# Level 2 of a four-level model on 8 cores: the side attention's steps halved on TensorE and dealt out by hand

### Which function is being tuned?

```python
xn = _layernorm(x, axis=-1)
x = x + _L2_attn_ref(xn, ...) + _L2_ffn_ref(xn, ...)

def _L2_attn_ref(x, Wc_down, Wq_up, Wkv_up, Wc_proj):   # 16 heads of 8, one shared key and value
    latent = x @ Wc_down
    q = (latent @ Wq_up).reshape(Bsz, Tlen, N_HEAD, HEAD_DIM)
    kv = latent @ Wkv_up
    k, v = (kv[..., :HEAD_DIM], kv[..., HEAD_DIM:])
    att = jnp.einsum('bthd,bsd->bhts', q, k) * scale
    att = jnp.where(causal[None, None], att, -jnp.inf)
    att = jax.nn.softmax(att, axis=-1)
    y = jnp.einsum('bhts,bsd->bthd', att, v).reshape(Bsz, Tlen, C)
    return y @ Wc_proj

def attn_layer(x, Wqkv, qs, ksc, Wo):      # in the stack
    q, k, v = jnp.split(x @ Wqkv, 3, -1)
    q, k = rotary(l2norm(q) * qs), rotary(l2norm(k) * ksc)
    return local_attention(q, k, v) @ Wo
def ffn_layer(x, g, bln, W1, b1, W2, b2):
    a, gate = jnp.split((layernorm(x) * g + bln) @ W1 + b1, 2, -1)
    return a * gelu(gate) @ W2 + b2
for i in range(DEPTH):
    x = attn_layer(shift_tokens(x), ...) + x
    x = ffn_layer(shift_tokens(x), ...) + x
```

### Which lines change?

Two things change. The ticks of `TWO_UNITS` are cut at other places; the order of the stack's own work is the same on TensorE and on ScalarE. The side attention's steps no longer come by a rate: `dealt` gives to each step two places. On TensorE the product of a `score`, `turned` or `weigh` step is split in two halves (other products come whole at the first place), the first after one tick and the second after a later one; on the other engines a step comes at its second place (two ticks later for a `turned` step that falls in ticks 6 or 7). Five steps go in the first round, three in each of rounds 1 to 4, two in each of rounds 5 to 11, and six in the drain. The number of instructions and their sizes stay as they were.

```diff
--- before.py
+++ after.py
@@ -513,35 +513,35 @@
 
 
 TWO_UNITS = (
-    {"tensor": "weigh:pa q:a probs:pb k:a weigh:pb turn_out:pa",
-     "scalar": "square_q:a exps:pb square_k:a keep_out:pa keep_v:a square_q:b unit_scale:a",
-     "vector": "rotate_q:a rotate_k:a",
+    {"tensor": "weigh:pa q:a",
+     "scalar": "square_q:a",
+     "vector": "rotate_q:a",
      "gpsimd": "add_k:a add_q:a unit_q:a"},
-    {"tensor": "",
-     "scalar": "keep_out:pb",
+    {"tensor": "probs:pb k:a weigh:pb turn_out:pa",
+     "scalar": "exps:pb square_k:a keep_out:pa",
+     "vector": "rotate_k:a",
+     "gpsimd": ""},
+    {"tensor": "v:a q:b turn_out:pb",
+     "scalar": "keep_v:a square_q:b unit_scale:a keep_out:pb",
      "vector": "normal:pb norms_q:a norms_k:a rotate_q:b refine:a norms_k:b",
      "gpsimd": "add_q:b"},
-    {"tensor": "v:a q:b",
-     "scalar": "square_k:b",
-     "vector": "",
-     "gpsimd": ""},
-    {"tensor": "turn_out:pb k:b v:b out:p turn_q:a centre:p",
-     "scalar": "keep_v:b keep_q:a norm_square:p",
+    {"tensor": "k:b v:b out:p turn_q:a",
+     "scalar": "square_k:b keep_v:b keep_q:a",
      "vector": "rotate_k:b after_attention:p",
      "gpsimd": "unit_k:a add_k:b"},
-    {"tensor": "turn_k:a var:p",
-     "scalar": "unit_scale:b keep_k:a norm_scale:p",
+    {"tensor": "centre:p turn_k:a var:p",
+     "scalar": "norm_square:p unit_scale:b keep_k:a norm_scale:p",
      "vector": "norms_q:b",
      "gpsimd": ""},
-    {"tensor": "",
+    {"tensor": "scores:a",
      "scalar": "",
      "vector": "refine:b norm:p",
      "gpsimd": "unit_q:b"},
-    {"tensor": "",
+    {"tensor": "turn_q:b",
      "scalar": "gelu_set:p keep_q:b keep_k:b gelu:p",
      "vector": "",
      "gpsimd": "unit_k:b"},
-    {"tensor": "scores:a turn_q:b gate:p turn_k:b up:p scores:b probs:a",
+    {"tensor": "gate:p turn_k:b up:p scores:b probs:a",
      "scalar": "",
      "vector": "less_top:a hidden:p",
      "gpsimd": ""},
@@ -1297,25 +1297,25 @@
-                interleave(tensor(pe), beside["tensor"](pe), beside["pace"])
+                interleave(tensor(pe), beside["tensor"](pe), beside["pace"]["tensor"])
...
-                interleave(vector(dve), beside["vector"](dve), beside["pace"])
+                interleave(vector(dve), beside["vector"](dve), beside["pace"]["vector"])
...
@@ -1766,7 +1766,7 @@
             "Z2": z_second, "R": result, "UW": u_and_w, "read": new_values, "step": state, "project": project}))
 
     return {"tensor": tensor, "vector": vector, "gpsimd": gpsimd, "scalar": scalar,
-            "pace": paced(4, 1, 42, 1.55), "done": (sem("kept"), len(steps))}
+            "pace": dict.fromkeys(("tensor", "vector", "gpsimd", "scalar"), paced(4, 1, 42, 1.55)), "done": (sem("kept"), len(steps))}
 
 
 def causal_attention(core, st):
@@ -1794,6 +1794,25 @@
              + [("turned", n, r) for n in (1, 2) for r in (0, 1)] + [("weigh", 1, 0, 2)]
              + [("turned", n, r) for n in (1, 2) for r in (2, 3)] + [("weigh", 1, 2, QUADS)]
              + [("back", t) for t in range(TILES)] + [("turn",), ("out",)])
+
+    def dealt():
+
+        in_round, rounds = len(TWO_UNITS), 12
+        at = [(tick, tick) for tick in (3, 4, 5, 7, 9)]
+        for s in range(1, rounds):
+            first = s * in_round
+            at += [(first + 2, first + 3), (first + 5, first + 6)]
+            if s <= 4:
+                at.append((first + 9, first + in_round))
+        at += [(rounds * in_round + tick,) * 2 for tick in (0, 1, 2, 3, 5, 7)]
+
+        def kept(i):
+            after = at[i][1]
+            return after + 2 if steps[i][0] == "turned" and after % in_round in (6, 7) else after
+
+        halves = [t for parts in at for t in parts]
+        keeps = [kept(i) for i in range(len(steps))]
+        return {"tensor": halves.count, "vector": keeps.count, "scalar": keeps.count, "gpsimd": keeps.count}
 
     def sb_r(name, shape):
         return st.ctx.enter_context(nc.sbuf_tensor(f"{st.tag}_{name}", shape, mybir.dt.float32r))
@@ -1860,7 +1879,9 @@
             for i, quad in enumerate(quads):
                 mm = pe.matmul(bank[:, cols(i, keys)], qu[rows_of(r), quad, cols(t, P)], kA[rows_of(r), 0:keys],
                                start=False, stop=True, skip_group_check=True)
-            return mm
+                if 2 * i + 2 == len(quads):
+                    yield mm
+            yield mm
 
         def turn_max(t):
             for j in range(4):
@@ -1870,19 +1891,23 @@
         def turned(n, r):
             t, s = blocks[n]
             if t == s:
-                pe.matmul(bank, diagonal16[:, :], over(eye16[:, :], [0, 4], [1, P]), start=True, stop=False,
-                          skip_group_check=True)
-            pe.matmul(bank, kA[rows_of(r), cols(s, P)], qu[rows_of(r), :, cols(t, P)],
-                      start=(t != s), stop=False, skip_group_check=True)
-            return pe.matmul(bank, less[rows_of(r), :], top_rows[rows_of(r), t, :], start=False, stop=True,
-                             skip_group_check=True)
+                yield pe.matmul(bank, diagonal16[:, :], over(eye16[:, :], [0, 4], [1, P]), start=True, stop=False,
+                                skip_group_check=True)
+            mm = pe.matmul(bank, kA[rows_of(r), cols(s, P)], qu[rows_of(r), :, cols(t, P)],
+                           start=(t != s), stop=False, skip_group_check=True)
+            if t != s:
+                yield mm
+            yield pe.matmul(bank, less[rows_of(r), :], top_rows[rows_of(r), t, :], start=False, stop=True,
+                            skip_group_check=True)
 
         def weigh(t, first, end):
             for r in range(first, end):
                 for s in range(t + 1):
                     mm = pe.matmul(bank[rows_of(r), :], vp[:, s, :], exp_scores[:, slot(t, s, r), :], start=(s == 0),
                                    stop=(s == t), skip_group_check=True)
-            return mm
+                if 2 * (r + 1 - first) == end - first:
+                    yield mm
+            yield mm
 
         def turn_back(t):
             for j in range(4):
@@ -1908,7 +1933,14 @@
             if i >= 1:
 
                 pe.wait_ge(sem("beside_kept"), i)
-            products[kind](*which).then_inc(sem("beside_product"), 1)
+            product = products[kind](*which)
+            if kind in ("score", "turned", "weigh"):
+                next(product)
+                yield
+                next(product).then_inc(sem("beside_product"), 1)
+            else:
+                product.then_inc(sem("beside_product"), 1)
+                yield
             yield
 
     def scalar(act):
@@ -2007,7 +2039,7 @@
             yield
 
     return {"tensor": tensor, "vector": vector, "gpsimd": gpsimd, "scalar": scalar, "steps": len(steps),
-            "pace": paced(6, 0.8, 8, 0.3),
+            "pace": dealt(),
             "done": (sem("beside_kept"), len(steps))}
 
 
```

More of the change, by code:

```diff
@@ L1313, in _ @@
             def _(pool):
-                interleave(gpsimd(pool), beside["gpsimd"](pool), beside["pace"])
+                interleave(gpsimd(pool), beside["gpsimd"](pool), beside["pace"]["gpsimd"])
             @block.scalar
             def _(act):
-                interleave(scalar(act), beside["scalar"](act), beside["pace"])
+                interleave(scalar(act), beside["scalar"](act), beside["pace"]["scalar"])
             block.sync(sync)
```

### What did one profiled run look like?

The page is one execution under the profiler, slowest core; times in us unless marked ns, Lnnn a source line. Parts: engine busy times, 40 slices in busy tenths (PEclk is TensorE's granted clock), DMA queues, the critical chain, the costliest instruction groups (busy, mean ns, idle before and its releaser), DMA issues. The chain is left out here.

```text
span 551.8 us, 15044 instructions; the slowest of 8 cores (546.3 to 551.8 us)
## 1 busy us (share of the span) xinstructions
PE 470.1 (85%) x5978; PEld 327.2 (59%) x5978; DVE 379.5 (69%) x894; ACT 311.5 (56%) x669; POOL 175.9 (32%) x166
## 2 busy tenths in 40 slices
PE   5998469887776699999888899989989887798985
PEld 3997156665652457657565565655656565465664
DVE  4754867676358577887887867777686745758863
ACT  3643223564444376767767787687867834644442
POOL 1530315022003451624516145161441601512440
PEclk9889768999988999999999999999999999899999
DMA  8952080000011610162135007015200101679800
GB/s 226 271 162 58 9 258 1 22 10 1 22 70 28 209 32 14 31 188 61 25 68 185 9 24 238 11 31 175 74 23 10 41 4 39 191 218 281 264 2 11
DMA packets 29270, 49.62 MB, mean 90 GB/s; under 512 B 4752, under 2 KB 22032, under 8 KB 28304
## 3 DMA queue, kind: packets, MB, share of 16 engines
q1 hardware_dynamic: 28928, 48.52, 30.0%
q10 hardware_dynamic: 272, 0.13, 0.1%
HBM read 35.82 MB, written 6.42 MB: 77 GB/s over the span
## 5 line engine op out<-in xcount | busy, mean ns | idle before, releaser
L1095 POOL TENSOR_TENSOR s_cs<-s_cs,s_sn 128x512 f32<-128x512 f32 x56 | 70.6, 1270 | 179.9 <-DVE s_sn L1165 179.9
L1104 POOL TENSOR_TENSOR s_qn<-s_cs,s_rn 128x512 f32<-128x512 f32 x52 | 54.7, 1062 | 35.9 <-DVE s_rn L1183 35.9
L991 ACT ACTIVATE s_sq<-psum 128x512 f32<-128x512 f32 x56 | 33.3, 595 | 42.7 <-PE psum L805 42.4
L805 PE MATMUL psum<-l_wqkv,s_ya 128*128 128x512 f32 x84 | 47.5, 665 | 9.7 <-DVE s_sn L1165 6.5
L1161 DVE TENSOR_TENSOR s_cs<-psum,s_tab 128x512 f32<-128x512 f32 x56 | 38.4, 686 | 12.7 <-ACT s_sq L991 12.7
L805 PE MATMUL psum<-s_wqkv,s_ya 128*128 128x512 f32 x84 | 44.0, 617 | 2.6 <-DVE s_sn L1165 2.2
L794 PE MATMUL psum<-pack_first,s_qn 128*128 128x128 f32 x224 | 36.2, 285 | 11.2 <-POOL s_qn L1104 9.4
L1047 ACT ACTIVATE s_va<-psum 64x256 f32<-64x256 f32 x96 | 36.3, 378 | 13.2 <-PE psum L805 12.3
L1081 ACT ACT_TABLE_LOAD x32 | 41.1, 1283 | 0.6
L1165 DVE TENSOR_TENSOR s_sn<-psum,s_tab 128x512 f32<-128x512 f32 x56 | 38.1, 681 | 0.0
L1176 DVE TENSOR_REDUCE s_ss<-s_sq 128x8 f32<-128x512 f32 x56 | 36.8, 680 | 1.9 <-ACT s_sq L991 1.0
(11 more groups left out here) (413 smaller groups left out, 1146.4 us busy)
## 6 DMA issues: line engine op xcount, KB each, us to landing
rel_d<-s_raw SPq DMA_DIRECT2D x8, 768.0 KB, 5.9
s_vb<-s_va SPq DMA_DIRECT2D x72, 65.0 KB, 2.0
l_wqkv<-in_l_wqkv SPq DMA_DIRECT2D x3, 1536.0 KB, 10.3
s_wqkv<-in_l_wqkv SPq DMA_DIRECT2D x3, 1536.0 KB, 9.8
s_rel<-rel_d SPq DMA_DIRECT2D x8, 512.0 KB, 7.3
s_w<-in_l_w SPq DMA_DIRECT2D x8, 384.0 KB, 9.5
s_wo<-in_l_wo SPq DMA_DIRECT2D x6, 512.0 KB, 9.2
s_expert_weights<-in_l_wg SPq DMA_DIRECT2D x8, 192.0 KB, 5.8
```

The lines of the kernel that those rows point to most:

```text
L805: pe.matmul(wide_bank(kind, u), ya[:, tile(s)], wqkv[(s // 2) % 2][:, cols(i * U + g, BANK)], start=True, stop=True).then_inc(sem(done), 1)
L991: act.activation(sq[:, kind, :], wide_bank(("q", "k")[kind], u), ACT.Square).then_inc(sem(("q_squared", "k_squared")[kind]), 1)
L1095: engine.tensor_tensor(cs[:, kind, u % 3, :], cs[:, kind, u % 3, :], sn[:, kind, u % 2, :], ALU.add).then_inc(sem(("q_sum", "k_sum")[kind] ...
L1104: engine.tensor_tensor(qn[:, kind, u % 2, :].rearrange("p (h d) -> p h d", h=8), cs[:, kind, u % 3, :].rearrange("p (h d) -> p h d", h=8), ...
```

### How fast was the old version?

| | before |
|---|---|
| median of 3 runs (lowest, highest) | 556.27 us (553.3, 557.85) |
| the profiled execution: its time, its span | 553.61 us, 551.8 us |
| TensorE matmuls busy | 470.1 us, 85% of the span |
| VectorE busy | 379.5 us, 69% |
| ScalarE busy | 311.5 us, 56% |
| GpSimd busy | 175.9 us, 32% |

### What happened to the run time?

Slower: a run takes 5.0% more time than it did.

The changed kernel took 591.69 us (median of 4 runs, 579.81 to 600.37) against 556.39 us before (median of 4, 553.3 to 557.85). The ratio is 1.0504, with a 95% interval of 1.0452 to 1.0557: slower by about 28 us. The ratio leaves out executions in which the cores of one die ran longer at a lower clock, so of the changed kernel it takes only those of 586.75 and 579.81 us. In the profiled execution (586.75 us) cores 6 and 7 were granted less clock than the others (0.81) from about 427 us on, so I read the changed kernel on core 5, and the kernel before on the same core.

What follows compares the result with a forecast made beforehand. TensorE was taken to set the pace in level 2, though not alone, with its idle time to be won: 5.6 - 1.5 + 0.5 = 4.6 us, from 556.3 to about 551.7 us, range 545.5 to 557.5 us.

Steps and rivals of the forecast that it cites:

- the heavier filling and draining: Start and end of level 2, where TensorE waits for lack of independent work: put at 0.5 us won.
- the gain in the rounds: Side-attention halves laid in TensorE's waits in every round: half of 11.2 us of waits, 5.6 us, won.
- delays that come back further along: Halves delay the norm and MLP chain a little, and a wait can return ahead of the next q: 1.5 us lost.
- The waits that the halves should fill: TensorE's waits ahead of `centre` (3.0 us), turn_q:b (3.2 us) and `gate` (5.0 us), together 11.2 us.
- the rival that the prediction named: Stream's dependent chain bounds a round; halves add about 0.5 us in each of 12: about 562 us; slower by over 1%: 0.08.

### Why was the prediction wrong?

The change was forecast to bring 4.6 us, to 551.7 us. It cost 5.0% (ratio 1.0504), about 28 us. On core 5 (548.1 us before, 569.9 us after), 21.8 us of the loss can be followed: 12.1 us up to VectorE's first `after_attention` of level 2 (the filling), 6.6 us over the ten rounds behind it, 1.8 us in the drain and 1.3 us behind that.

The main cause is the filling. The first five side steps were moved ahead, from ticks 7, 9, 12, 15 and 19 to ticks 3, 4, 5, 7 and 9 of the first round. TensorE then stood 4.3 us for preparations that VectorE and GpSimd reach only with their own first side step, and its clock was at half (1.2 GHz) for about 20 of the next 24 us. With this early filling alone put into the kernel before, the first `after_attention` came 10.5 us later on the mean of the eight cores (11.4 us in the changed kernel), and a core that had taken 546.3 us took 559.5 us. With both preparations run at the start of the level in the changed kernel, the stall was gone and the first `after_attention` came 4.9 to 10.5 us earlier, 7.1 us on the mean. The other 4.3 us remained; that they are the price of dependent side steps in a round with little other work is likely, but no run isolated it. The Trainium skill, "TensorE: Matmul & The Clock Gate", Part 1, says that the default state is the throttled one and that activity releases it; the trace of core 5 agrees in kind, as the clock was 0.50 in and behind the stall and 1.00 again in the full rounds.

How much of this is the clock can be read from the cores themselves. The changed kernel and three variants of it kept a stall of 4.0 to 4.3 us (one with VectorE's preparation alone at the start, one with a half moved ahead of scores:a, one with a read-out a tick later). On their 32 cores the clock was then at half for 13.7 to 27.3 us, and the first `after_attention` came 30.2 to 34.3 us after the stall's end: 31.3 to 31.5 us where it was at half for 20.5 us, and 34.2 to 34.3 us where it was 27.3 us. That is about 0.3 us for each us at half. By this I estimate about 6 of core 5's 12.1 us for the half clock and about 3 for the stall (4.3 us where there had been a wait of 1.1 us); the rest goes with the additional side work ahead of the first `after_attention` (24 side matmuls instead of 10).

The step of the prediction that failed here is the term that put the heavier filling and draining down as 0.5 us won. It had the wrong sign, and the drain cost 1.8 us too. No row stood behind this term: the rows that were read begin at 215 us, and the first side product came at 186 us. I treated the first round as room for more work and didn't follow what the first step needs, or what TensorE's clock does where the engine is already short of work.

The second step that failed is the gain in the rounds, put at 5.6 us won less 1.5 us for delays that come back further along. The waits that the halves should fill (`centre` for the stream, turn_q:b for GpSimd's unit vectors, `gate` for the normed tile) were rightly named: the three fell from 9.5 to 0.8 us in ten rounds. The mistake was to count a filled wait as won time. TensorE was idle for 17.2 us in those rounds before and for 24.4 us after, and the ten rounds grew from 229.3 to 235.8 us, although they held 24 side steps instead of 30. The prediction had costed only TensorE's part of each step. The other part, the read-out on VectorE or ScalarE, moved to a fixed place too. In the first four rounds VectorE's 0.70 us reduction, now ahead of the norms of unit b, pushed the scale, the key copy and the MLP's norm back by 0.8 us. With that read-out one tick later, and TensorE's order untouched, these four rounds fell from 95.2 to 92.3 us (90.5 us before). With a half placed at TensorE's new largest wait instead (9.0 us at scores:a), that wait fell to 4.3 us, another grew from 0.5 to 4.5 us, and the ten rounds only fell from 235.8 to 235.2 us. So the chain through the other engines, not TensorE's work, set these four rounds, and the 0.8 us that VectorE's read-out adds to it is the main cause of the loss in them.

This is near the rival that the prediction named, a chain-bound round with 0.5 us more in each of twelve: on core 5 it was 1.2 us in each of the first four rounds and 0.3 us in each of the next six. For the first four the rival had the place wrong, as the delay enters on VectorE and not through TensorE's halves. In two later rounds it enters as the rival said. In the seventh, the two halves of a weighing product, about 1 us each, lay ahead of turn_q:b and of `gate`, and `gate` began 6.62 us after the milestone (`after_attention`) instead of 5.37 us; the round took 24.3 instead of 23.3 us. In the tenth, a half of four matmuls, 1.91 us, lay ahead of `centre`, which began 2.16 us after the milestone instead of 0.73 us; the round took 23.8 instead of 23.0 us. These two rounds make up the 1.8 us that the later six lost, the others cancelling out, but no run took these halves away. What the drain's 1.8 us come from (six side steps were moved into it) was not isolated either. The rival's 562 us left the filling out, and the measured median of 591.69 us lies 30 us above it.

Open is what sets the clock in the rounds and behind them, and with it the difference between the 21.8 us followed here and the 28 us of the ratio. In the profiled execution core 3 was at half clock for about 20 us of the ten rounds, took 243.7 us for them and ended at 577.8 us; cores 6 and 7 were granted 0.81 from about 427 to 583 us and ended at 585.0 and 584.8 us. No core of the kernel before had less than the full clock in its ten rounds, and its slowest core ended at 551.8 us. No run tells whether the change brings this on.

### What carries over to other kernels?

Before work is put into a waiting engine's gaps, follow both halves of it: the product, and the engine that must take it out, in program order, against the chain that ends the stage. A lazily started generator carries its preparation to its first step on every engine, so moving that step ahead moves the preparation into the critical order; issued apart at the start of the level, it cost about 7 us less here. Read the rows of the stretch in which a moved step will land, the filling and the drain too. When filling the largest wait wins nothing, the wait is a symptom; look at what the releasing engine did just before.

### What did the runs show of the hardware?

A VectorE copy took twelve times as long in another place. In the kernel before, on core 5, and in the changed kernel the same copies read:

```profile
184.48 0.20 DVE L1961 COPY s_wk<-pack_later 64x128 f32<-64x128 f32 x1
...
184.87 0.41 DVE L1966 COPY s_wq<-pack_later 64x512 f32<-64x512 f32 x1
```

```profile
179.37 2.45 DVE L1993 COPY s_wk<-pack_later 64x128 f32<-64x128 f32 x1
...
180.84 1.24 DVE L1998 COPY s_wq<-pack_later 64x512 f32<-64x512 f32 x1
```

In the changed kernel GpSimd was in its 1.04 us and 1.26 us operations (L1104 at 178.33, L1095 at 179.33 us) at that time, and VectorE's next row begins at 180.59 us, where the second of them ends. The Trainium skill, "SBUF — State Buffer", section "SBUF: two separate sides", says that VectorE and GpSimd share a port pair as an exclusive lock, and that a VectorE operation in a two-port mode is blocked for the whole of a GpSimd operation that started first. The trace fits it, but no run here isolated it.

The other surprise is how long a clock stays low in thin work. On core 5 it fell within one stall of 4.29 us, was 0.50 on average for 10 us, and 0.65 and 0.83 in the next two stretches of 10 us, though TensorE was busy for 7.86 and 8.06 us of the first two.
